# A gated graph network: the next item's aggregation moved behind all products of the present one

**Profile.** One profiled execution on the slowest core, in us unless ns is written; L12 is line 12 of the kernel. 1 busy time (PEld: TensorE's weight loads), 2 busy tenths in 40 slices (PEclk: granted clock), 3 DMA queues, 4 the chain that ended last, 5 costly groups with the idle time before them and its releaser, 6 DMA issues.

```text
span 393.2 us, 6465 instructions
## 1 busy us (share of the span) xinstructions
PE 368.3 (94%) x2176; PEld 191.4 (49%) x2176; DVE 305.4 (78%) x630; ACT 279.6 (71%) x416; POOL 310.2 (79%) x280
## 2 busy tenths in 40 slices
PE   6568799999999999999999999999999999999981
PEld 5223354455555555545555455555555555555540
DVE  3998788797987878787979878785766767677775
ACT  3354578788878878787888788787786766766641
POOL 2345899999989999999999899999785775855560
PEclk9696999999999999999999999999999999999997
DMA  8595436417161462828162415327243246534212
GB/s 237 130 192 81 77 86 107 108 28 160 26 134 30 80 109 54 135 53 125 37 142 42 86 28 69 67 53 108 54 77 84 56 81 108 108 87 101 54 53 80
DMA packets 112655, 34.72 MB, mean 88 GB/s; under 512 B 87664, under 2 KB 112496, under 8 KB 112624
## 3 DMA queue, kind: packets, MB, share of 16 engines
q1 hardware_dynamic: 111904, 33.60, 43.7%
q10 hardware_dynamic: 720, 0.72, 0.7%
HBM read 9.15 MB, written 4.19 MB: 34 GB/s over the span
## 4 chain that ended last, share of the span: by engine, by line
PE 83%; DVE 6%; POOL 4%; issue 3%; DMA 2%; ACT 1%; POOLq 0%; SPq 0%; DVEq 0%
PE ps_r L269 8%; PE ps_r L267 8%; PE ps_r L268 8%; PE ps_z L268 8%; PE ps_z L267 8%; PE ps_z L269 8%; PE ps_agg L261 4%; PE ps_agg L262 4%; PE ps_hn L267 4%; PE ps_hn L268 4%; PE ps_hn L269 4%; PE ps_in L268 4%; PE ps_in L267 4%; PE ps_in L269 4%; DMA x_in<-in_x 2%
## 5 line engine op out<-in xcount | busy, mean ns | idle before, releaser
L688 POOL TENSOR_TENSOR hT<-n,d 128x512 f32<-128x512 f32 x79 | 100.1, 1267 | 41.6 <-DVE d L516 41.5
L682 POOL TENSOR_TENSOR d<-hT,n 128x512 f32<-128x512 f32 x79 | 102.5, 1297 | 2.6 <-ACT n L383 2.6
L496 DVE TENSOR_TENSOR agg_hl<-ps_agg,agg_hl 128x512 f16<-128x512 f32 x80 | 55.1, 689 | 50.2 <-ACT agg_hl L366 48.9
L383 ACT ACTIVATE n<-t,bih,unscale 128x512 f32<-128x512 f32 x79 | 64.2, 813 | 33.8 <-DVE t L510 33.8
L695 POOL TENSOR_TENSOR hT_hl<-hT,hT_hl 128x512 f16<-128x512 f32 x64 | 74.1, 1157 | 9.6 <-ACT hT_hl L402 9.5
L366 ACT CAST agg_hl<-ps_agg 128x512 f16<-128x512 f32 x80 | 46.8, 584 | 32.8 <-PE ps_agg L262 31.6
L504 DVE SCALAR_TENSOR_TENSOR t<-ps_hn,bhn,r 128x512 f32<-128x512 f32 x79 | 59.1, 748 | 9.9 <-ACT r L370 7.9
L370 ACT ACTIVATE r<-ps_r,bsum,unscale 128x512 f32<-128x512 f32 x79 | 61.6, 779 | 5.2 <-PE ps_r L269 0.5
L376 ACT ACTIVATE ps_z<-ps_z,bsum,unscale 128x512 f32<-128x512 f32 x80 | 60.0, 750 | 7.2 <-PE ps_z L269 6.7
L510 DVE TENSOR_TENSOR t<-ps_in,t 128x512 f32<-128x512 f32 x79 | 54.7, 692 | 8.6 <-DVE t L504 0.5
L516 DVE TENSOR_TENSOR d<-ps_z,d 128x512 f32<-128x512 f32 x79 | 54.0, 683 | 2.5 <-POOL d L682 1.9
(11 more groups left out here) (101 smaller groups left out, 697.9 us busy)
## 6 DMA issues: line engine op xcount, KB each, us to landing
x_in<-in_x SPq DMA_DIRECT2D x16, 256.0 KB, 3.9
adj_in<-in_adj SPq DMA_DIRECT2D x16, 256.0 KB, 4.5
out<-x_in SPq DMA_DIRECT2D x15, 256.0 KB, 2.4
nat<-hT_hl SPq DMA_TRANSPOSE x64, 3.2
wt<-in_weight_t ACTq DMA_DIRECT2D x1, 320.0 KB, 4.5
hT_hl<-nat SPq DMA_TRANSPOSE x16, 3.1
out<-x_in SPq DMA_DIRECT2D x2, 128.0 KB, 2.3
wih<-in_w_ih_t ACTq DMA_DIRECT2D x1, 192.0 KB, 3.2
```

Of the source, the lines that this page charges most:

```text
L383: nc.scalar.activation(n_sb[k % 2][:, :], t_sb[k % 2][:, :], ACT.Tanh, bias=bih[:, 2:3], scale=unscale[:, 0:1]).then_inc(n_ready, 1)
L682: nc.gpsimd.tensor_tensor(d_sb[k % 2][:, :], hT[g][:, :], n_sb[k % 2][:, :], ALU.subtract).then_inc(diff_ready, 1)
L688: nc.gpsimd.tensor_tensor(hT[g][:, :], n_sb[k % 2][:, :], d_sb[k % 2][:, :], ALU.add).then_inc(h_ready, 1)
```

**Starting point.**

- median of three runs: 394.78 us
- the profiled execution: time, span: 395.14 us, 393.2 us
- TensorE busy: 368.3 us (94%)
- GpSimd, VectorE, ScalarE busy: 310.2, 305.4, 279.6 us
- mean granted clock of TensorE: 0.976
- z*d on VectorE (L516), mean: 683 ns
- VectorE's idle time before the low half of the aggregate (L496): 50.2 us, 48.9 of it ended by the high half
- GpSimd's idle time before the update (L688): 41.6 us, 41.5 of it ended by z*d

**Task.**

```python
h = jnp.maximum(_layernorm(x), 0.0)
for l in range(5):
    m = h @ weight[l]
    agg = einsum('bij,bid->bjd', adj != 0, m)
    gi, gh = agg @ w_ih.T + b_ih, h @ w_hh.T + b_hh
    r = sigmoid(i_r + h_r); z = sigmoid(i_z + h_z)
    n = tanh(i_n + r * h_n)
    h = (1.0 - z) * n + z * h
out = x + h * nodemask[..., None]
```

**Change tried.** TensorE: the aggregation of the next item comes behind from_agg of the present one and no longer between from_h and from_agg. ScalarE: the high half of the next aggregate comes behind sigma of z, no longer first in the step. VectorE: its low half comes behind pre_n, ahead of z*d of the item before.

```diff
@@ tensor
                 if step < ITEMS:
                     from_h(step)
+                    if step == LAST:
+                        output(LAST - 2)
+                    from_agg(step)
                     if step + 1 < ITEMS:
                         aggregate(step + 1)
-                    else:
-                        output(LAST - 2)
-                    from_agg(step)
@@ scalar
             for step in range(ITEMS):
-                if step + 1 < ITEMS:
-                    agg_high(step + 1)
                 if step < LAST:
                     sigmoid_r(step)
                 if 0 <= step - 2 < ITEMS:
@@
                     sigmoid_z(step)
                 if step == LAST:
                     last_tanh(1)
+                if step + 1 < ITEMS:
+                    agg_high(step + 1)
@@ vector
             for step in range(ITEMS):
-                if step + 1 < ITEMS:
-                    agg_low(step + 1)
                 if step == LAST:
@@
                 if step < LAST:
                     rhn(step)
                     pre_n(step)
+                    agg_low(step + 1)
                 if 1 <= step < LAST - 1:
                     zdiff(step - 1)
```

**Effect.** The kernel now needs 3.7% more time.

The changed kernel takes 409.44 us (median of four runs, 407.62 to 410.05) against 394.92 us for the kernel before, also of four: a ratio of 1.037, 95% interval 1.033 to 1.041. The profiled execution took 410.05 us with a span of 408.0 us, 14.8 us more than before.

What follows compares the result with a forecast made beforehand. TensorE was taken to bound the kernel where the change acts. To 394.92 us before, stalls add 10 to 12 us, less 1 or 2 won at the start: 403.5 us, range 393.5 to 415.

Steps and rivals of the forecast that it cites:

- Nothing to win where TensorE is full: TensorE, busy all 70.00 us of a 70 us stretch, keeps the same work in another order, so nothing is gained there.
- About 0.15 us of slack per item: Between z's last product and the aggregate's use: 2.37 us available, 2.22 us needed for sigma of z and both halves.
- The loop at about 4.4 us: z*d, GpSimd update, h's high half, sigma of z, both halves: 4.58 us, about 4.4 with overlaps, against 4.32 per item.
- GpSimd's rstd and h0 make it late: GpSimd, busy 66.05 of 70 us, adds rstd and h0 to some items, and then the update is late.
- VectorE's normalising and edge work delays the low half: On VectorE, normalising and edge work delays the aggregate's low half, as rstd and h0 delay GpSimd's update; no separate size.
- 0.8 to 1 us per five items, over some 62 items: Estimated TensorE stall from the change, 10 to 12 us in all, less 1 or 2 at the start.
- An item of a last layer: Such an item skips h's halves and gives some of the lost time back; no size given.
- One or two microseconds won at the start: In the ramp, where the first items wait for their data, the change could give back a microsecond or two.

**Why the prediction was right, and which of its steps missed.**

**The main cause.** The time rises from 394.92 to 409.44 us because the low half of the next aggregate now ends just before TensorE needs it, and because ACT and VectorE reach it only behind operations that wait for GpSimd. Two delays then reach TensorE which had not held it up before. One is a loop from item to item: z*d on VectorE, update on GpSimd, high half of h on ACT, sigma of z, high half and low half of the aggregate, z*d. A round takes 4.48 us in the trace against 4.33 us of TensorE work per item. The other is GpSimd's rstd (the root in the layer norm) and h0 (the first h of a group, added from its two halves), about 1.2 us each for every group that enters. In the 45 items from 8 to 53 (from one start of pre_n, the sum before tanh, to the other), which went from 194.92 to 207.78 us, each was taken away alone and both together, with one profiled execution for each row:

| changed kernel, items 8 to 53 | us | over the kernel before |
|---|---|---|
| as it is | 207.78 | 12.86 |
| loop cut (z*d ahead of pre_n) | 203.41 | 8.49 |
| h0 and the root left out on GpSimd | 201.79 | 6.87 |
| both | 195.70 | 0.78 |

Taking both away gives back 12.08 of 12.86 us, with the aggregation still behind all products. So the later place on TensorE costs next to nothing by itself in this stretch, 0.78 us at most. Putting TensorE's order back alone, with ACT and VectorE as changed, gave 418.5 us, slower still.

**Nothing to win where TensorE is full: right.** Before, TensorE was busy for 70.00 of 70 us at full clock. The changed kernel does 395 matmuls in that window in place of 421. Its busy time fell only from 70.00 to 68.12 us, its weight loads from 35.66 to 32.15. The Trainium skill, Perfetto Trace Analysis, § Identifying the Most-Contended Engine, says that matmul busy share is a poor measure of how near TensorE is to its limit and names the busy share of weight loads among what to use in its place. The trace agrees on the first, as matmuls fell by 6% and busy time by 3%. The weight loads show the loss too large, with a fall of 10%.

**About 0.15 us of slack per item: right.** The prediction took 2.37 us for aggregation and nine products and 2.22 us for sigma of z and both halves. With h's high half moved between sigma of z and the aggregate's high half, 0.52 us more, an item took 4.71 us, 0.38 more than 4.33; so 0.14 us had been left.

**The loop at about 4.4 us: right in kind, its cost half of what it was.** It measured 4.48 us. Against TensorE's work per item that is 0.15 us too long, where the prediction had 0.08 (4.4 against 4.32). That the loop, and not the way from TensorE's last product of z to the low half, holds plain items was shown by cutting it at two different links: z*d ahead of pre_n, and h's high half behind the aggregate's. Both gave 4.33 us for plain items. But the totals were 403.6 and 408.6 us, so the loop alone isn't the whole cause.

**GpSimd's rstd and h0 make it late: right.** Leaving them out took 5.99 us from the 45 items in the changed kernel, 7.71 us with the loop cut. The two were taken out together, so their shares weren't told apart.

**VectorE's normalising and edge work delays the low half: not borne out as a cause of its own.** With GpSimd relieved and that work kept, every five items took 22.4 us, five rounds of the loop. With the loop cut as well they took 21.74 us against 21.65 before, which leaves 0.09 us for it at most.

**0.8 to 1 us per five items, over some 62 items: mis-sized in both factors.** The loss was (207.78 - 194.92) / 9 = 1.43 us per five in the 45 items. With rstd's root and h0 left out it was (201.79 - 194.92) / 9 = 0.76, five times the loop's 0.15, where the prediction's loop came to 0.4; rstd and h0 made the other 0.67. The number of items was too large in turn: behind item 53 the kernel loses only about 1 us up to item 77 (its lag grows from 12.79 to 13.82 us). So the 10 to 12 us came near the 12.9 lost in the stretch in part by luck, as the two errors offset each other. An item of a last layer, which has no halves of h to make, was to give some back: by the kernel's order the first of them is item 54, so there is none in the 45. The last group enters at item 55, and how much of the smaller loss behind it is due to either was not told apart.

**One or two microseconds won at the start: not kept.** The changed kernel was ahead by 2.7 us at item 3 (43.83 against 46.55 us) and level at item 8 (68.96 against 69.03 us). The lead is not shown to come from TensorE's new order: with that order put back and the rest as changed, item 3 came at 42.64 us, earlier still. TensorE's granted clock can have had a part in it. The kernel before ran at half clock (0.50, the level of 1.2 GHz) from 31 to 36 us, behind a wait of 3.12 us for a transfer. The changed kernel did so from 31 to 34 us, behind one of 2.20 us, and again from 45 to 47 us.

**Where the rest of the time went.** With the right loss in the stretch and nothing won at the start the estimate would have been near 408 us (394.9 + 12.9); the forecast of 403.5 was short by 5.9 us, inside the range of 393.5 to 415. About 1 us more is lost up to item 77 and 0.9 us at item 78, which with the 12.9 make up the 14.8 us. At item 78 VectorE has z*d of item 77 ahead of r*hn, and that waits for GpSimd's update of item 76 and its d of item 77, which follow z*d of item 76. In the kernel before, z*d of item 76 started 0.61 us behind the start of item 77's pre_n (372.71 to 373.32 us). In the changed kernel it comes after the low half, 1.53 us behind it (386.54 to 388.07 us). With z*d put ahead of pre_n this item took 4.36 us, where the changed kernel takes 6.27.

**What to carry to other kernels.**

An operation that feeds a full engine needs spare time against the lateness of every engine ahead of it in program order, not only against its own inputs: here 0.15 us was enough for the inputs and too little for a GpSimd that is busy for 94% of the stretch. When an order is changed, follow the new waits around until they come back to where they began and compare one round with the full engine's work per item; 4.48 against 4.33 us decided this case before any other detail. When a loop has been cut and time is still missing, look item by item: here two of five were cured and the other three named the second cause.

**What the runs showed of the hardware.**

GpSimd's power on 128x4 elements took 1.01 us, almost as long as h0's addition on 128x512 (1.16 us), while a multiply and add of the same 128x4 took 0.19 us. For these tiles it was the operation and not the size that cost. And TensorE's busy time did not tell how much it got done: in the changed kernel with h0 and the root left out it counts as busy for 70.00 of 70 us with 411 matmuls, in the kernel before for 70.00 with 421.
